# Indirect transfers in short runs, each behind the landing of the one in front

## The edit

The scatters of a group run as runs of 3, 3 and 2 tiles, and of 3 and 3. The gathers run as four runs of 2, one of 4 and one of 2. Each run has a semaphore of its own, and GpSimd waits for all transfers of the run in front before it issues the next. `deviation(2)` stands behind the first run, `deviation(4)` ahead of the second group's scatters; `normalise(4)` and `statistics(4)` stand earlier in their engines' programs, as does the first `normalise`. `ranks(0)` and `sort(0)` stand one step later, `experts_of(1)` one unit later. `finish` has six pieces instead of four, with the last ones behind the dense units 2 and 3.

```diff
-    NORM_AT = [(1, 7), (2, 4), (3, 4)]
+    NORM_AT = [(1, 6), (2, 4), (3, 4)]
-    PIECES = [(0, 0, NT), (0, NT, 2 * NT), (1, 2 * NT, 3 * NT), (1, 3 * NT, DN)]
+    RUNS = [[3, 3, 2], [3, 3]]
+    PIECES = [(0, 0, 2), (0, 2, 4), (0, 4, 6), (0, 6, 8), (1, 8, 12), (1, 12, 14)]
...
             def load_sorted(j):
                 g, _, n = TILE_UNITS[j]
-                sp.wait_ge(scattered[g], 16 * GN[g])
+                for r, n_run in enumerate(RUNS[g]):
+                    sp.wait_ge(scattered[g][r], 16 * n_run)
...
-            store(0, 2, out_ready, 1)
-            store(2, 2, out_ready, 2)
-            store(4, 2, out_ready, 3)
-            store(B - 2, 1, out_ready, 4)
+            store(0, 2, out_ready, 2)
+            store(2, 2, out_ready, 4)
+            store(4, 2, out_ready, 5)
             store(B - 1, 1, y_taken, len(UNITS))
+            store(B - 2, 1, out_ready, 6)
...
-                if (i, q) == (2, 7):
+                if (i, q) == (3, 0):
                     ranks(0)          # TensorE; sort(0) of VectorE moves likewise
...
-                if u == TU[3] + 1:
+                if u == TU[3] + 2:
                     experts_of(1)
...
             features(3)
+            normalise(4)
             sorted_features(1)
...
-                if u == TU[1]:
-                    normalise(4)
...
             take_batch(B - 1)
+            statistics(4)
             take(0)
             choose(3)
             split(TU[1])
             sort(1)
             take(1)
-            statistics(4)
...
                 if kind == "dense" and at < 2:
-                    finish(at)
-                if kind == "dense" and at == 2:
-                    finish(2)
-                    finish(3)
+                    finish(2 * at)
+                    finish(2 * at + 1)
+                elif kind == "dense":
+                    finish(at + 2)
...
-            def scatter(g, t):
-                pool.indirect_dma_start(...).then_inc(scattered[g], 16)
+            def scatter(g, r):
+                if r >= 1:
+                    pool.wait_ge(scattered[g][r - 1], 16 * RUNS[g][r - 1])
+                for t in range(sum(RUNS[g][:r]), sum(RUNS[g][:r + 1])):
+                    pool.indirect_dma_start(...).then_inc(scattered[g][r], 16)
 
             def gather(k):
                 g, first, last_tile = PIECES[k]
                 pool.wait_ge(y_stored[g], 16 * len(group_units(g)))
+                if k >= 1:
+                    pool.wait_ge(gathered[k - 1], 16 * (PIECES[k - 1][2] - PIECES[k - 1][1]))
...
-            for t in range(GN[0]):
-                scatter(0, t)
-                if t == 3:
+            for r in range(len(RUNS[0])):
+                scatter(0, r)
+                if r == 0:
                     deviation(2)
             deviation(3)
+            deviation(4)
             pool.wait_ge(slots_ready, 2)
             pool.wait_ge(norm_done, GP[1])
-            for t in range(GN[1]):
-                scatter(1, t)
-                if t == 2:
-                    deviation(4)
+            for r in range(len(RUNS[1])):
+                scatter(1, r)
```

More of the change, by code:

```diff
@@ L266, in moe_adaln_ffn @@
         cleared = sem("cleared")
-        scattered = [sem(f"scattered{g}") for g in range(NG)]
+        scattered = [[sem(f"scattered{g}_{r}") for r in range(len(RUNS[g]))] for g in range(NG)]
         gathered = [sem(f"gathered{k}") for k in range(len(PIECES))]
@@ L1272, in deviation @@
                 pool.tensor_tensor(shift[:, cols], neg_mean[:, cols], rstd[:, cols], ALU.mult).then_inc(rstd_done, 1)
-            def scatter(g, t):
-                pool.indirect_dma_start(out=sorted_dram[g],
-                                        out_offset=bass.IndirectOffsetOnAxis(ap=slot_u[g][:, t:t + 1], axis=0),
-                                        in_=norm[:, G0[g] + t, :], in_offset=None).then_inc(scattered[g], 16)
+            def scatter(g, r):
+                if r >= 1:
+                    pool.wait_ge(scattered[g][r - 1], 16 * RUNS[g][r - 1])
+                for t in range(sum(RUNS[g][:r]), sum(RUNS[g][:r + 1])):
+                    pool.indirect_dma_start(out=sorted_dram[g],
+                                            out_offset=bass.IndirectOffsetOnAxis(ap=slot_u[g][:, t:t + 1], axis=0),
+                                            in_=norm[:, G0[g] + t, :], in_offset=None).then_inc(scattered[g][r], 16)
             def gather(k):
```

## The program it belongs to

```python
# stage 1: c = sum of two weighted experts + the shared one, per batch
out = sum_e dense_w[b, e] * ((gelu(x @ gate[e]) * (x @ up[e])) @ down[e]) + shared(x)
# stage 2: per token
h = (c - mean(c)) / sqrt(var(c) + 1e-5) * gamma + beta
shared_out = silu(h @ q(sw1).T) @ q(sw2).T          # q: ternary weights times a row scale
p = softmax(h @ router_w.T); e = argmax(p)
routed = p[e] * (silu(h @ q(ew1[e]).T) @ q(ew2[e]).T)
x = c_input + shared_out + routed                  # c_input is x itself
```

## The kernel as it stood

| what | value |
|---|---|
| time, median of 3 | 196.94 us (195.59 to 197.18) |
| the profiled execution: its time | 194.98 us |
| the profiled execution: its span | 193.2 us |
| TensorE busy | 163.5 us (85%) |
| VectorE busy | 137.1 us (71%) |
| ScalarE busy | 115.0 us (59%) |
| GpSimd busy | 86.0 us (45%) |
| chain that ended last: TensorE / VectorE / issue / another core or an unknown queue | 46% / 18% / 15% / 5% |
| 14 gathers (L1284), busy and mean | 13.4 us, 959 ns |
| 14 scatters (L1275), busy and mean | 15.5 us, 1110 ns |
| mean granted TensorE clock | 0.965 |

### Its profile

The page is one execution under the profiler, slowest core; times in us unless marked ns, Lnnn a source line. Parts: engine busy times, 40 slices in busy tenths (PEclk is TensorE's granted clock), DMA queues, the critical chain, the costliest instruction groups (busy, mean ns, idle before and its releaser), DMA issues.

```text
span 193.2 us, 4961 instructions
## 1 busy us (share of the span) xinstructions
PE 163.5 (85%) x1615; PEld 147.1 (76%) x1615; DVE 137.1 (71%) x350; ACT 115.0 (59%) x281; POOL 86.0 (45%) x139
## 2 busy tenths in 40 slices
PE   0698799999999999889989988989769794799940
PEld 0377699999999999689878968769669693599830
DVE  0446999985689999978999979856746430583825
ACT  3428765664667596797953576777484561576410
POOL 5080000000999867980999887100670077000730
PEclk9999999999999999999999999999979998599996
DMA  4998469998000000000000001600115812032333
GB/s 122 297 340 280 128 201 295 311 341 254 3 14 17 19 14 17 2 19 14 3 14 17 28 31 56 189 18 0 31 41 145 255 41 54 14 98 81 97 98 109
DMA packets 26824, 19.83 MB, mean 103 GB/s; under 512 B 4712, under 2 KB 23536, under 8 KB 26800
## 3 DMA queue, kind: packets, MB, share of 16 engines
q1 hardware_dynamic: 25616, 17.38, 30.1%
q0 software_dynamic: 896, 1.84, 3.4%
q10 hardware_dynamic: 288, 0.30, 0.7%
HBM read 13.28 MB, written 5.64 MB: 98 GB/s over the span
## 4 chain that ended last, share of the span: by engine, by line
PE 46%; DVE 18%; issue 15%; ACT 5%; another core or an unknown queue 5%; SPq 4%; DMA 3%; POOL 2%; DVEq 0%; ACTq 0%; POOLq 0%
PE ps_out L461 6%; DVE a L902 4%; PE ps_up L657 4%; PE ps_gate L657 4%; PE ps_up L447 3%; PE ps_up L449 3%; PE ps_gate L447 3%; PE ps_up L448 3%; PE ps_gate L449 3%; PE ps_gate L448 3%; DMA region<-in_L_cond_skill_down 3%; DVE x_tok L1085 2%; ACT norm L763 2%; PE ps_out L478 2%
## 5 line engine op out<-in xcount | busy, mean ns | idle before, releaser
L717 ACT ACTIVATE g_sb<-ps_gate 128x512 f32<-128x512 f32 x48 | 28.5, 593 | 27.1 <-PE ps_gate L449 25.5
L896 DVE SCALAR_TENSOR_TENSOR a_sb<-g_sb,mix_w,ps_up 128x512 f32<-128x512 f32 x32 | 23.9, 746 | 7.8 <-PE ps_up L449 3.6
L447 PE MATMUL ps_gate<-x,w 128*128 128x256 f16 x96 | 26.7, 278 | 1.7 <-DVE x L872 1.4
L447 PE MATMUL ps_up<-x,w 128*128 128x256 f16 x96 | 26.5, 276 | 1.5 <-DVE a L896 1.4
L448 PE MATMUL ps_gate<-x,w 128*128 128x256 f16 x96 | 26.6, 277 | 0.0
L449 PE MATMUL ps_gate<-x,w 128*128 128x256 f16 x96 | 26.6, 277 | 0.0
L448 PE MATMUL ps_up<-x,w 128*128 128x256 f16 x96 | 26.5, 276 | 0.0
L449 PE MATMUL ps_up<-x,w 128*128 128x256 f16 x96 | 26.5, 276 | 0.0
L1284 POOL DMA_INDIRECT routed<-routed_scratch,slot_u x14 | 13.4, 959 | 27.5 <-DMA routed_scratch<-w 23.8
L477 PE MATMUL ps_out<-w,a 128*128 x128 | 23.4, 219 | 1.2 <-DVE a L902 0.7
L866 DVE SCALAR_TENSOR_TENSOR w<-region,w 128x512 f16<-128x512 f32 x26 | 17.4, 683 | 8.5 <-ACT w L701 5.9
(11 more groups left out here) (148 smaller groups left out, 397.6 us busy)
## 6 DMA issues: line engine op xcount, KB each, us to landing
region<-in_L_cond_skill_gate SPq DMA_DIRECT2D x8, 256.0 KB, 4.0
region<-in_L_cond_skill_up SPq DMA_DIRECT2D x8, 256.0 KB, 4.5
region<-in_L_cond_skill_down SPq DMA_DIRECT2D x8, 256.0 KB, 5.0
x_tok<-in_x SPq DMA_DIRECT2D x4, 256.0 KB, 6.6
f_raw<-in_L_ffn_expert_w SPq DMA_DIRECT2D x1, 1024.0 KB, 10.3
routed_scratch<-w SPq DMA_DIRECT2D x4, 256.0 KB, 4.1
sorted_scratch<-zeros SPq DMA_DIRECT2D x1, 960.0 KB, 9.9
sorted_scratch<-zeros SPq DMA_DIRECT2D x1, 832.0 KB, 10.6
```

Of the source, the lines that this page charges most:

```text
L447: pe.matmul(dst, w16[:, w_cols(e, 0, col)], x16[:, 0, xs], start=True, stop=False)
L717: act.activation(g_sb[:, Q % 2, :], ps_gate[Q % 2][:, :], ACT.Gelu_apprx_tanh, scale=1.0 / WS).then_inc(gelu_done, 1)
L896: dve.scalar_tensor_tensor(out=dst, in0=g_sb[:, Q % 2, :], scalar=weight, in1=ps_up[Q % 2][:, :], op0=ALU.mult, op1=ALU.mult).then_inc(pro ...
```

## Measured

The kernel now needs 1.7% less time.

The kernel went from 196.60 us (median of 10) to 193.44 us (median of 10, 191.15 to 195.50): a ratio of 0.983, 95% interval 0.978 to 0.987. The profiled execution took 192.44 us with a span of 190.6. Where the executions of a kernel scatter, its ratio and interval are of the faster ones alone, and the traces of "two runs in flight" and "all runs, old places", taken in slower executions, are read for the order of events, not for their length.

The account below looks back on a forecast made before the run. TensorE is busiest, but stalls from back-to-back indirect transfers were taken to set the end. Removing 7.5 us ahead of the last gathers plus 1.7 after gives 9, less 2 given back: 7 us, to 190.0, 8 in 10 between 185.5 and 196.

Parts of the forecast that it names:

- 6 of the 8.9 us stall go, and 4.0 shrinks to 2: VectorE's two waits for TensorE units, until 166.38 and 187.09: with paired gathers each ends at a pair's landing.
- The 2 us that I gave back for stalls that stay in part: Allowance taken off the best-case gain of 9 us, leaving 7 us, from 196.9 to 190.
- a landing costs 1.5 us per break: GpSimd's gathers: landing about 1.5 us after issue; group 0's pairs take 8 x 1.25 + 4 x 1.5 = 16 us.
- in time: Group 0's gather pairs, taking 16 us, are over by 169, before group 1's gathers start at about 171.
- 1.8 us of the 7.5: Time removed ahead of the last gathers: 6 + 3 - 1.5 = 7.5 us, starting them at about 171 instead of 178.3.
- 13.2: From group 1's gathers' start to the end: 10.5 us to last landing plus 2.7 for last sum and store, instead of 14.9.
- without the norm's 3.4 us wait the end comes 3 us earlier: ScalarE's 3.4 us wait for a deviation computed between two scatters goes almost wholly, counted as 3 us ahead of last gathers.
- the scatters' breaks lose 1.5 us ahead of the first tile unit: First scatters gain 2 breaks of 1.5 us, partly filled by a deviation: 1.5 us lost; second group's break about even.
- The strongest way to be slower: Stalls don't come from gathers' crowding; breaks remain, pairs push last gathers and dense tail back: about 199.5 us; slower 0.09.

Follow-up runs that it names:

- two runs in flight: Changed kernel, but each gather run waits for the landing of the run but one in front; four executions 195.43 to 199.97 us, median 198.91.
- all runs, old places: Kernel before with gathers and scatters in runs, but norm, statistics, deviation(4), ranks, sort and experts_of(1) in old places; median 193.62 us, ratio 0.981.

## Looking back

### Why the prediction was right in its cause and too high in its gain

The change puts GpSimd's indirect transfers in short runs, each behind the landing of the one in front, and moves the norm, the ranks and the expert numbers. I forecast 190.0 us with 185.5 to 196 as range; it took 193.44 from 196.60, so 3.2 us were gained where 7 were forecast.

**The main cause: a stream of gathers without a break holds up TensorE's results, and the waits between the runs break it.** With these waits alone taken out of the changed kernel it took 198.93 us against 193.44 (ratios to the kernel before 1.014 and 0.983), and waits of VectorE of 4.84 and 3.90 us were back. The kernel before with the gathers in these runs (the pieces, the waits, and the order of sums and stores that goes with them) and nothing else changed took 189.65 us against 195.87 (ratio 0.968, 0.963 to 0.973), and VectorE's waits of 8.9 and 4.0 us became 1.46 and 1.12. The whole change gained only half of that, because the placement and the scatters' runs cost time, and in both kernels the gathers, now a longer chain, end last.

**Forecast: 6 of the 8.9 us stall go, and 4.0 shrinks to 2.** The mechanism was right, the size too cautious: 8.90 became 1.46 and 4.00 became 0.36. The 2 us that I gave back for stalls that stay in part were not needed for them; that the time still came out above 190.0 is the work of the terms below, and that it lies in the range is partly that the errors offset each other.

**Forecast: a landing costs 1.5 us per break, the largest term that was mis-sized.** I took it from the gap between the last gather's end and the end of the stall. Measured on GpSimd, a break between gather runs costs 2.3 to 3.9 us of idle time where the unbroken stream has 0.3, so 2.0 to 3.6 us each. Group 0's pairs therefore took 20.3 us (156.17 to 176.50) and not 16; I had them over by 169, "in time". They ended later than the last results of group 1 were taken by VectorE (170.16) and stored, and from there the gathers set the end. Group 1's gathers, forecast for 171 instead of 178.29, started at 176.50: 1.8 us of the 7.5 came. From their start to the end the span took 14.1 us where I had 13.2, against 14.9 before. The last landing was seen at 187.80, where the stall of the kernel before had ended at 187.09; the end gained because only one short sum stands behind that landing, where three groups stood before.

**Forecast: without the norm's 3.4 us wait the end comes 3 us earlier. This step failed.** The wait went, to 0.3 us, and nothing behind it came earlier. Group 1's scatters started when VectorE had worked out the slots, at 136.31 against 136.29 before, and TensorE took up the sorted rows at 149.45 against 149.48. So it idled 3.69 us in front of them instead and ran the next unit at a granted clock of 0.50 (12 products in 2.77 us, 1.50 before). The first gather started at 156.17 instead of 154.79, 1.4 us later where I had it about 1.5 us earlier before counting the stall. The moves of the ranks, the sort and the expert numbers had no term in the forecast. The placement alone (norm, statistics, deviation, ranks, sort and expert numbers in their new places) made the kernel slightly slower, 197.32 us (ratio 1.007, 1.003 to 1.011). Added to the gathers' runs it took them from 189.65 to 194.28 us (ratio 0.968 to 0.992); TensorE then works under the unbroken scatters, and VectorE waits 3.73 us for its results there.

**Forecast: the scatters' breaks lose 1.5 us ahead of the first tile unit.** In the changed kernel this came: TensorE took up the first sorted rows of group 0 at 125.96 instead of 124.60, 1.4 us later, though it waited 3.24 us for them. The same runs in the kernel before, beside the gathers' runs, gave 3.0 us later in its trace, and a ratio of 0.981 (0.974 to 0.988) against 0.968 (0.963 to 0.973) without the scatters' runs. The cost is likely larger than the term, but its size is not settled.

**The strongest way to be slower, that the stalls don't come from the gathers and the pairs push the end back to 199.5**, was wrong in its first half. Its second half is what limited the gain: the pairs did hold the last gathers back until 176.50. Why two pairs landed in 4.07 and 3.23 us in the changed kernel and in 2.50 and 2.58 with the gathers' runs alone stays open. The stores beside them don't explain it by their amount: the other queue moved 0.20 MB during each of the two slow landings, and 0.19 and 0.20 MB during landings of 2.58 and 2.62 us with the gathers' runs alone.

### What to carry to other kernels

In these kernels a wait that the profile couldn't name ("remote"), and that ended 1.2 to 1.8 us after the last of a stream of indirect transfers, belonged to the stream, though nothing in the program ties them. Where you see one, break the stream with a wait that truly binds, measure whether the wait goes, and do it only where other engines work beside it. Price each break by the landing in the trace (2.5 us or more here and 0.7 to start again, where the next gather would have started after 1.25), and ask whether the chain of runs, now longer, becomes the end. Before moving work ahead, look at what the next unit waits for: an idle time moved in front of TensorE's work can come back with half the clock (0.50 after 3.69 us of idling here, but 1.00 after the 3.24 us at 125.96).

### What the runs showed of the hardware

Four kernels with the gathers unbroken show one pattern: while they go out (8 in about 10 us, 6 in 7.3), VectorE and ScalarE wait for TensorE's results by up to 8.9 us, and the last such wait ends 1.3 to 1.8 us after the last gather has ended on GpSimd (164.55 to 166.38, 169.19 to 170.97, 168.63 to 170.14, 169.92 to 171.71; in the dense units 185.62 to 187.09). TensorE's own records put some of these products long before that. In the kernel before, those that VectorE took up at 166.38 are recorded until 158.90; in the changed kernel, the same ones are recorded until 160.14 and taken up at 160.18:

```profile
156.95 1.95 PE L657 MATMUL ps_up<-region 128*128 128x128 f32 x16
158.19 1.95 PE L661 MATMUL ps_up<-region 128*128 128x128 f32 x16
```

The ends of matmuls in a profile are modelled, so whether TensorE finished late or only the news of it came late is not shown. Unbroken scatters do the same (144.56 to 145.95). A backlog is not needed: with each pair of gathers waiting only for the pair but one in front, the waits never bound, a gather started every 1.25 us as in the burst, and VectorE waited 5.57 us. A short run does little: while the four gathers of group 1 went out together in the kernel with the gathers' runs alone (172.79 to 177.56), VectorE waited 1.12 us. What in GpSimd or the DMA engines holds the results up, the work of issuing or the transfers themselves, is not shown.

The Trainium skill, "SBUF — State Buffer", section "SBUF: two separate sides", has only VectorE and GpSimd share a port, and ScalarE never wait for one. With the gathers back to back again ScalarE waited 5.84 us as well, so by that rule the port alone doesn't explain the stall; this is argued, not tested.
